# A two-layer graph kernel on one core: the first step redrawn around W2

### What does this kernel compute?

```python
# x (64,128,256), adj (64,128,128), W (256,512), W1 (512,256), W2 (256,512)
deg = adj.sum(-1, keepdims=True)
agg = einsum('bij,bjf->bif', adj, x) / maximum(deg, 1e-6)
x1  = layernorm(x + relu(concatenate([x, agg], 2) @ W.T))

H  = (adj != 0)
Dn = 1 / einsum('nce,ne->nc', H, adj[:, 0, :])      # 0 where the sum is not positive
Be = 1 / H.sum(1)
conv(v, W, b) = Dn * (H @ (Be * (H.T @ (v @ W.T)))) + b
h   = relu(conv(x1, W1, b1))                        # 512 features
h   = layernorm(h) * gamma + beta
out = layernorm(2 * x1 + conv(h, W2, b2))
```

### Which lines change?

W2's load is issued ahead of W1's, and W2 is transposed right after pair 0's adjacency, into banks 6 and 7 (before: 3 and 4). W1's transposes follow later. The y products of pair 1 move from step 1 into step 0, on each side of the turning of pair 1's adjacency. The sums over W2 come after u of pair 0, and `spread_sums` moves into step 1, behind the neighbours' products of pair 1. VectorE centres W2 and copies beta in step 1, the latter after `add_y` of pair 1. The high and the low part of W2 are made in four pieces instead of one, and pair 3's `pick` goes ahead of them on GpSimd. No product, copy or load is added or left out. In the diff, a line "..." marks what is left out.

```diff
         ps_dn = [bank[5][:, 0:2 * P], bank[0][:, 2 * P:4 * P]]
-        ps_vec, ps_b2 = bank[6][:, 0:3 * KH + KD], bank[0][:, 2 * P:4 * P]
+        ps_vec, ps_b2 = bank[6][:, 0:3 * KH + KD], bank[5][:, D:2 * D]
         ps_warm = bank[1][:, 0:P]
         ps_hub = [bank[n][:, D:2 * D].rearrange("p (g e) -> p g e", g=2) for n in (0, 5)]
-        ps_w2 = [bank[3], bank[4]]
+        ps_w2 = [bank[6], bank[7]]
         ps_cols = bank[2][:, 0:KD * P].rearrange("p (k v n) -> p k v n", k=KD, v=2)
...
                     .then_inc(s_vectors_in, 16)
-            sp.wait_ge(s_w_in[1], 16)
+            sp.wait_ge(s_w_in[2], 16)
             load_x(0, 2)
             load_adj(0, 2)
-            sp.wait_ge(s_w_in[2], 16)
+            sp.wait_ge(s_w_in[1], 16)
             load_adj(0, 3)
...
                 if is_step(i, c, 1):
-                    pool.wait_ge(s_w_hi[2], 1)
-                    low_part(w2c[LOW][:, :], w2g[:, :], w2c[HIGH][:, :], s_w_lo[2])
+                    pick(0, 3)
+                    for k in range(KH):
+                        pool.wait_ge(s_w_hi[2], k + 1)
+                        low_part(w2c[LOW][:, k], w2g[:, k], w2c[HIGH][:, k], s_w_lo[2])
                 if is_last(i, c - 1):
...
                     inverse_root(i, c - 3, rstd2[:, (c - 3) % 2], veps2, s_veps2, s_rstd2)
-                if live(i, c + 2) and later(i, c, 1):
+                if live(i, c + 2) and later(i, c, 2):
                     pick(i, c + 2)
...
             def copy_dn(c):
...
                 act.wait_ge(s_dn_ps, c + 1)
+                if c == 0:
+                    act.wait_ge(s_b2_ps, 1)
                 nc.scalar.activation(dn_wide[:, c].rearrange("p e g -> p g e"),
...
                 nc.scalar.activation(sum_cols[:, :, 1], ps_cols[:, :, 1, 0], ACT.Copy).then_inc(s_cols, 1)
+
+            def high_w2():
+
+                for k in range(KH):
+                    act.wait_ge(s_centred, k + 1)
+                    nc.scalar.activation(w2c[HIGH][:, k], w2g[:, k], ACT.Copy).then_inc(s_w_hi[2], 1)
...
                 scale_edges(0, 0)
+                copy_dn(0)
+                copy_b2()
                 copy_x_t(0, 1)
-                copy_dn(0)
-                high_parts(1, w1t, ps_z)
-                copy_b2()
                 scale_adj(0, 1)
                 copy_w2()
+                copy_yb(0, 1, 0)
                 copy_adj_t(0, 1)
+                copy_yb(0, 1, 1)
+                scale_edges(0, 1)
+                high_parts(1, w1t, ps_z)
+                copy_u(0, 0)
                 copy_sums()
-                copy_u(0, 0)
-                scale_edges(0, 1)
             def step(i, c):
...
                     return
-                if live(i, c):
-                    copy_yb(i, c, 0)
+                if live(i, c) and later(i, c, 2):
+                    for g in range(2):
+                        copy_yb(i, c, g)
                 if is_step(i, c, 1):
-                    act.wait_ge(s_centred, KH)
-                    nc.scalar.activation(w2c[HIGH][:, :], w2g[:, :], ACT.Copy).then_inc(s_w_hi[2], 1)
-                if live(i, c):
-                    copy_yb(i, c, 1)
-                if live(i, c + 1):
+                    scale_adj(i, 2)
+                    copy_x_t(i, 2)
+                    high_w2()
+                if live(i, c + 1) and later(i, c, 2):
                     copy_x_t(i, c + 1)
...
             copy_x_t(0, 0)
+            act.dma_start(w2_raw[:, :, :], w2.rearrange("(b p) f -> p b f", p=P)).then_inc(s_w_in[2], 16)
+            high_parts(0, wab, ps_z)
             act.dma_start(w1_raw[:, :, :], w1.rearrange("(b p) f -> p b f", p=P)).then_inc(s_w_in[1], 16)
-            high_parts(0, wab, ps_z)
-            act.dma_start(w2_raw[:, :, :], w2.rearrange("(b p) f -> p b f", p=P)).then_inc(s_w_in[2], 16)
             run(act, step)
...
                 add_y(0, 0)
+                low_part(x_t, ps_x_t[:, :], s_x_hi, s_x_t, 2)
                 gather(0, 0, pre1, stats1, s_pre1, s_stats1)
                 merge(0, 0, stats1, mv1, veps1, s_mv1, s_veps1)
-                low_part(x_t, ps_x_t[:, :], s_x_hi, s_x_t, 2)
+                scale_g(0, 0)
+                low_yb(0, 1, 0)
+                norm1(0, 0)
                 mark_edges(0, 2)
-                scale_g(0, 0)
-                norm1(0, 0)
+                invert_counts(0, 1)
+                low_yb(0, 1, 1)
                 low_parts(1, w1t, ps_z)
-                invert_counts(0, 1)
                 sum_adj(0, 2)
-                centre_w2()
-                copy_beta()
                 low_u(0, 0)
...
                     return
-                if live(i, c):
+                if live(i, c) and later(i, c, 2):
                     low_yb(i, c, 0)
...
                     scale_q(i, c - 2)
-                if live(i, c):
+                if live(i, c) and later(i, c, 2):
                     low_yb(i, c, 1)
...
                     scale_g(i, c)
+                if is_step(i, c, 1):
+                    centre_w2()
                 if live(i, c):
                     add_y(i, c)
+                if is_step(i, c, 1):
+                    copy_beta()
+                if live(i, c):
                     gather(i, c, pre1, stats1, s_pre1, s_stats1)
...
             def turn_w1():
+                pe.wait_ge(s_w2t, 2)
                 turn_weights(1, [(ps_z[k], [w1_raw[:, b, k * P:(k + 1) * P] for b in range(KH)]) for k in range(KD)])
...
             def turn_w2():
-                pe.wait_ge(s_pre1, 2)
+                pe.wait_ge(s_vec, 1)
                 turn_weights(2, [(ps_w2[j], [w2_raw[:, b, k * P:(k + 1) * P] for k in (2 * j, 2 * j + 1)
...
             def spread_b2():
...
                 pe.wait_ge(s_vec, 1)
-                pe.wait_ge(s_adj_hi, 1)
+                pe.wait_ge(s_picked, 2)
                 spread(ps_b2, [b2_col[:, k:k + 1] for k in range(KD)]).then_inc(s_b2_ps, 1)
...
                 turn_adj(0, 0)
+                turn_w2()
                 pe.wait_ge(s_picked, 2)
                 spread_dn(0)
-                pe.wait_ge(s_vec, 1)
-                turn_w1()
+                spread_b2()
                 neighbours(0, 0)
                 pe.wait_ge(s_dn_first, 1)
+                pe.wait_ge(s_b2_half, 1)
                 edge_products(0, 0)
-                spread_b2()
-                turn_w2()
-                pe.wait_ge(s_b2_half, 1)
+                y_product(0, 1, 0)
                 turn_adj(0, 1)
-                pe.wait_ge(s_x_t, 2)
+                y_product(0, 1, 1)
+                turn_w1()
+                move_u(0, 0)
                 sum_w2()
-                move_u(0, 0)
-                spread_sums()
...
                     return
-                if live(i, c):
+                if live(i, c) and later(i, c, 2):
                     for g in range(2):
                         y_product(i, c, g)
-                if live(i, c + 1):
+                if live(i, c + 1) and later(i, c, 2):
                     turn_x(i, c + 1)
...
                     neighbours(i, c)
+                if is_step(i, c, 1):
+                    spread_sums()
+                    turn_x(i, 2)
                 if live(i, c - 1):
...
                     if is_step(i, c, 1):
-                        pe.wait_ge(s_w_lo[2], 1)
+                        pe.wait_ge(s_w_lo[2], KH)
                     for order in LAST_ORDER if is_last(i, c - 1) else H_ORDER:
```

### Where does the old version spend its time?

The page is one execution under the profiler, slowest core; times in us unless marked ns, Lnnn a source line. Parts: engine busy times, 40 slices in busy tenths (PEclk is TensorE's granted clock), DMA queues, the critical chain, the costliest instruction groups (busy, mean ns, idle before and its releaser), DMA issues.

```text
span 423.7 us, 9393 instructions
## 1 busy us (share of the span) xinstructions
PE 411.3 (97%) x3015; PEld 382.0 (90%) x3015; DVE 383.0 (90%) x1230; ACT 286.1 (68%) x684; POOL 227.8 (54%) x332
## 2 busy tenths in 40 slices
PE   9879999999999999999999999999999999999992
PEld 7779999999999999999999899999999999999991
DVE  3898899999999999999998999999999999999885
ACT  2755667766676776667677666776766677676572
POOL 1335565446556544655655566565456656544571
PEclk9999999999999999999999999999999999999997
DMA  7431325443233433433444433324443336412002
GB/s 222 125 64 29 59 42 88 87 88 79 53 83 50 88 89 89 76 56 79 55 88 89 87 63 74 68 62 88 88 89 73 63 71 60 64 39 39 26 26 74
DMA packets 44924, 31.05 MB, mean 73 GB/s; under 512 B 6975, under 2 KB 44621, under 8 KB 44877
## 3 DMA queue, kind: packets, MB, share of 16 engines
q1 hardware_dynamic: 43372, 28.89, 34.6%
q10 hardware_dynamic: 1504, 1.57, 1.2%
HBM read 22.03 MB, written 8.42 MB: 72 GB/s over the span
## 4 chain that ended last, share of the span: by engine, by line
PE 92%; DMA 3%; DVE 2%; issue 1%; POOL 0%; ACT 0%; SPq 0%; POOLq 0%; DVEq 0%
PE bank L1045 46%; PE bank L1138 22%; PE bank L1055 7%; PE bank L1119 6%; PE bank L1020 3%; PE bank L1076 3%; PE bank L1152 2%; PE bank L1038 2%; DMA hub_sb<-in_adj_dram 2%; DMA w_raw<-in_L_gnn_W_dram 1%; PE bank L1036 1%; PE bank L963 1%; DVE w2g L627 0%; DVE w1t_low L620 0%; DVE x L756 0%
## 5 line engine op out<-in xcount | busy, mean ns | idle before, releaser
L400 POOL TENSOR_TENSOR rstd<-veps,minus_half 128x2 f32<-128x2 f32 x64 | 45.5, 711 | 110.7 <-DVE veps L706 110.7
L484 ACT ACTIVATE h<-bank,vec_cols 128x256 f32<-128x256 f32 x128 | 53.6, 469 | 47.6 <-PE bank L1045 47.6
L303 POOL TENSOR_TENSOR h_sq<-h_sq 128x256 f32<-128x256 f32 x62 | 45.0, 746 | 48.5 <-ACT h_sq L492 48.5
L1138 PE MATMUL bank<-w2c_high,h_high 128*128 128x258 f32 x256 | 68.4, 293 | 0.0
L1138 PE MATMUL bank<-w2c_low,h_high 128*128 128x258 f32 x256 | 65.6, 283 | 0.0
L711 DVE TENSOR_TENSOR h_low<-h,h_high 128x512 fp32r<-128x512 f32 x64 | 44.5, 696 | 13.9 <-ACT h_high L488 12.1
L1045 PE MATMUL bank<-u_t_high,w1t_high 128*128 128x256 f32 x256 | 50.7, 280 | 0.0
L1045 PE MATMUL bank<-u_t_high,w1t_low 128*128 128x256 f32 x256 | 50.6, 279 | 0.0
L1045 PE MATMUL bank<-u_t_low,w1t_high 128*128 128x256 f32 x256 | 50.5, 279 | 0.0
L513 ACT ACTIVATE yb_high<-bank 128x256 fp32r<-128x256 f32 x64 | 24.6, 385 | 37.3 <-PE bank L1045 33.0
L1138 PEld LDWEIGHTS bank<-w2c_high,h_high 128*128 128x128 f32 x256 | 48.5, 189 | 0.5 <-issue 0.2
(11 more groups left out here) (118 smaller groups left out, 1117.8 us busy)
## 6 DMA issues: line engine op xcount, KB each, us to landing
x_sb<-in_x_dram SPq DMA_DIRECT2D x31, 256.0 KB, 5.4
out_dram<-out_sb SPq DMA_DIRECT2D x31, 256.0 KB, 5.1
adj_sb<-in_adj_dram SPq DMA_DIRECT2D x30, 128.0 KB, 5.0
hub_sb<-in_adj_dram SPq DMA_DIRECT2D x30, 128.0 KB, 5.5
dn_wide<-dn_rows SPq DMA_DIRECT2D x30, 128.0 KB, 4.0
w_raw<-in_L_gnn_W_dram ACTq DMA_DIRECT2D x2, 512.0 KB, 4.7
w_raw<-in_L_gnn_W_dram SPq DMA_DIRECT2D x4, 128.0 KB, 3.6
dn_rows<-dn SPq DMA_DIRECT2D x30, 1.0 KB, 4.4
```

The lines of the kernel that those rows point to most:

```text
L303: nc.gpsimd.tensor_tensor(h_sq2[:, b], h_sq[:, 2 * b], h_sq[:, 2 * b + 1], ALU.add).then_inc(s_h_sq2, 1)
L400: nc.gpsimd.tensor_tensor(rstd, veps[:, :], minus_half[:, :], ALU.pow).then_inc(s_rstd, 1)
L484: nc.scalar.activation(h[:, m], z_part(i, c, m), ACT.Relu, bias=b1_col[:, m:m + 1]).then_inc(s_h, 1)
L1138: last = mm(ps_q[g][:, 0:D + 2], h_split[part][:, m, g, :], w2c[other][:, m, :], start=((part, m, other) == (HIGH, 0, HIGH)), stop=((part, ...
```

### What were the times without the change?

| | |
|---|---|
| median of 3 runs | 423.55 us (423.49 to 423.86) |
| the profiled execution | 425.55 us, span of its profile 423.7 us |
| TensorE busy in the span | 411.3 us (97%) |
| VectorE, ScalarE, GpSimd busy | 383.0, 286.1, 227.8 us |
| chain that ended last | TensorE 92%, DMA 3%, VectorE 2%, issue 1% |
| granted TensorE clock, mean | 0.994; 1.00 in each stretch up to 74 us |
| TensorE busy from 12 to 28 us, by stretches of 4 us | 3.21, 3.62, 4.00, 1.80 us |
| TensorE busy from 28 to 48 us | 20.00 of 20 us |
| longest waits of TensorE in the first 48 us | 2.2 us (yb low part), 1.0, 0.8, 0.2, 0.2 us |

### What was predicted before the run?

TensorE, without idle time from 28 us, was the bound, so the first z product's start decides; 3.4 us of new waits against 3.4 us of old ones left z within half a microsecond: 423.4 us, range 422.4 to 424.3 us.

### What happened to the run time?

Change in run time: +0.78%.

| | before | after |
|---|---|---|
| timed median | 423.52 us (423.49 to 423.86, 4 runs) | 426.67 us (426.45 to 428.03, 4 runs) |
| ratio | | 1.0078, 95% interval 1.006 to 1.0096 |
| the profiled execution | 425.55 us, span 423.7 us | 426.65 us, span 424.9 us |

The kernel became 3.15 us slower. The two profiled spans differ by only 1.2 us, so they do not account for the result. The profile after belongs to a typical execution (426.65 beside a median of 426.67). The profile before does not: its execution took 2.0 us more than the median of its kernel.

What follows compares the result with a forecast made beforehand.

Steps and rivals of the forecast that it cites:

- 3.4 us of new waits against 3.4 us of old ones: TensorE's waits ahead of pair 0's first z product: new 0.1 + 0.7 + 0.5 + 2.1 us, old 0.8, 0.2, 0.2 and 2.2.
- the largest old wait: TensorE's 2.2 us wait for y's low part, behind a 2.43 us mask on VectorE; the change was to remove it.
- The 0.15 given to a slower kernel: Chance that the whole kernel becomes slower by over 0.2%; within 0.2% had 0.58.
- within half a microsecond: Start of pair 0's first z product, 28.05 us before, was to move by less than half a microsecond.
- wait for x's low part: Pair 1's y product needs x's low part (0.69 us) behind two adds (0.76 us); TensorE idle about 0.7 us.
- wait for u's low part: Edge products wait about 0.5 us for u's low part, which comes behind W1's.
- wait for centring and beta: Ahead of z: VectorE needs some 2.7 us after the spread sums, TensorE covers little; a wait of about 2.1 us.
- The four new waits: New TensorE waits up to the first z product: 0.1, 0.7, 0.5 and 2.1 us, together 3.4 us.
- The way to the other side that I named: Two small waits do not arise, spread sums and z come over 1 us earlier: about 422.4 us; faster by over 0.2%: 0.27.

### Why was the prediction wrong?

The forecast was 423.4 us, no change, with a range of 422.4 to 424.3; measured were 426.67 us against 423.52, ratio 1.0078 (1.006 to 1.0096).

**The main cause.** The change puts the sums over W2 behind the y products of pair 1 and u of pair 0, and the spread of the sums and VectorE's centring behind the neighbours' products of pair 1. Nothing but the turning of x, some 0.6 us, is then left for TensorE while VectorE centres W2, adds y and copies beta, and the first z product, which stands behind all of that, waits 2.14 us. In a typical execution of the kernel before, the 2.9 us of y products of pair 1 covered the same work. Here are TensorE and VectorE of that execution:

```profile
21.21 0.60 PE L918 MATMUL bank<-ident,sum_cols 128*128 128x128 f32 x4
21.57 0.71 PE L1045 MATMUL bank<-wab_high,x_t_high 128*128 128x512 f32 x2
...
24.43 0.60 PE L1020 MATMUL bank<-ident,x_sb 128*128 128x128 f32 x4
...
26.19 0.40 PE L1045 MATMUL bank<-u_t_high,w1t_high 128*128 128x256 f32 x2
```

```profile
21.63 1.66 DVE L627 SCALAR_TENSOR_TENSOR w2g<-w2t,vec_cols,bank 128x256 f32<-128x256 f32 x4 [0.17 <-PE bank L918]
23.21 0.42 DVE L634 COPY beta_w<-bank 128x256 f32<-128x256 f32 x1
```

Two runs support this. With the spread put right behind the sums, and centring and beta copy ahead of pair 1's g and adds, z starts 1.89 us earlier and the kernel takes 425.31 us. With the sums in other banks, so that z need not wait for the centring, it takes 425.33 us. Each gives back 1.3 to 1.4 of the 3.15 us; the changed kernel's three smaller new waits, of 0.22, 0.72 and 0.80 us, are read from its trace, and no run takes them away by themselves.

**The step that failed: "3.4 us of new waits against 3.4 us of old ones".** The old ones were put too high. I took the largest old wait, 2.2 us for y's low part, as a part of every execution. It was a part of the one that was profiled. That one had taken 425.55 us beside a timed median of 423.55, which stood in my own table, and I did not ask why. A second profile of the unchanged kernel (execution 423.59 us, span 421.8) has no such wait: VectorE's mask of pair 3 began at 24.65 us, GpSimd's piece over W2, one instruction of 2.4 us, at 24.66, and the mask took 0.29 us. In the first profile the piece came first, by 0.11 us, and the mask took 2.43; y's low part stands behind it on VectorE. So the old waits are 0.79, 0.21 and 0.17 us, 1.17 in all, and not 3.37. Where a collision with the piece was forced, the unchanged kernel went from 423.43 to 425.26 us: a wait of this kind in every execution would have stood in the median.

The 0.15 given to a slower kernel had no mechanism beside it. And even against the first profile z is 1.16 us later and not within half a microsecond: the new waits are 0.5 us larger than the 3.4 us, and the kernel after turned pair 0's adjacency at 12.65 us against 12.07. That start, which the forecast put at nothing, differs between two executions of the unchanged kernel too (12.07 and 12.49 us).

The Trainium skill, "SBUF — State Buffer", section "Who interferes with whom", says that GpSimd and VectorE contend for one port pair. Of a VectorE operation in a two-port mode it says: "Whoever issues first gets the shared pair for the whole instruction"; and it counts among those that contend a VectorE operation with two SBUF inputs, against a GpSimd instruction that reads SBUF. These traces agree on the second kind: `dn`, two inputs from SBUF, on 128x2 elements and 0.16 us long alone, took 2.31 and 2.03 us when it started 0.08 and 0.37 us behind GpSimd's piece, and it ended within 0.02 us of the piece. `safe`, two inputs from SBUF as well, took 0.64 us where it met a shorter piece and 0.15 us at the same place in the second profile of the kernel before. `yb_low`, with one of its inputs from PSUM, took its usual time while the piece ran (0.75 us for two). The mask has one input, from SBUF, and was held too, 2.43 us; the same section counts its operation, `tensor_scalar`, among those that can take the pair in a two-port mode. In which mode it ran, no trace here shows.

**The sum, done again from typical executions of both.**

| us | before | after | predicted for after |
|---|---|---|---|
| wait for the picked adjacency | 0.79 | none | none |
| waits around W2's turning | 0.21 + 0.17 | none | none |
| wait for adj's low part | none | 0.22 | 0.1 |
| wait for x's low part | none | 0.72 | 0.7 |
| wait for u's low part | none | 0.80 | 0.5 |
| wait for centring and beta | none | 2.14 | 2.1 |
| sum | 1.17 | 3.88 | 3.4 |
| span | 421.8 | 424.9 | |

The waits differ by 2.71 us, the spans by 3.1, the timed medians by 3.15. Another 0.16 us lies at the start (pair 0's adjacency turned at 12.65 us against 12.49); 0.2 us stays unplaced.

**What held.** The forecast went by TensorE's waits up to the first z product, and these decide it: z starts 3.02 us later than in a typical execution before, and the span is 3.1 us longer. (The forecast said that TensorE is never idle behind 28 us; it waits 1.5 us near the end, for `q_sb`, in both kernels alike.) The four new waits came where they were forecast, 0.5 us larger in sum, 0.3 of that at u's low part. Had I put my 3.4 us against 1.2 us of old waits, the forecast would have been 2.2 us slower, about 425.8 us.

**GpSimd's piece cut in four.** The forecast had this as part of what takes the 2.2 us wait away. In a typical execution there is nothing to take away, and the cut alone costs: 424.18 us, ratio 1.0019 (1.001 to 1.0029). In its trace the pieces begin earlier, at 23.73 us and not 24.66, two of VectorE's small operations last 0.64 and 0.44 us, and TensorE waits 0.67 us for y's low part.

**The way to the other side that I named** was a faster kernel, in which the waits for x's and u's low parts do not arise. They did, 0.72 and 0.80 us long.

Left open: why the kernel before with the mask moved some 1.1 us earlier took 427.1 to 427.4 us in three of four executions. The profiled one took 425.59 us and shows a collision of `dn` and a wait of TensorE of 2.03 us. The three had a mean granted clock of 0.990 against its 0.995. The longest execution of the changed kernel, 428.03 us, had a lower one too, 0.991 against 0.994 in the others. No trace shows where that clock was lower, or whether it is the cause.

### What carries over to other kernels?

Compare the profiled execution's own time with the timed median before costing anything from its trace. If they differ by as much as one wait in it, that wait may be in this one execution only, and what the change removes has to be costed without it. A one-time chain that ends in a wait of the busiest engine (sum, spread, centre, copy) belongs early, with that engine's long work behind it. Moved last, it left 2.14 us of idle time here, and cutting it loose by other banks put 1.5 us of waits at its next reader.

### What did the runs show of the hardware?

- A start 0.1 us sooner or later can decide 2 us: two traces of the same kernel, of executions of 425.55 and 423.59 us, differ by whether VectorE's mask or GpSimd's 2.4 us piece started first. Of 34 further timed executions 33 took 423.11 to 423.68 us and one 425.88.
- A VectorE operation on two columns can take 2.31 us. Its own size (0.16 us) says nothing of what it costs next to GpSimd; the time left in GpSimd's instruction does. The three operations that the 2.4 us piece held ended 0.02, 0.02 and 0.14 us behind it.
- A small hold of this kind is in nearly every pair. In the typical execution of the kernel before `dn` took 0.16 us in three of its 32 instances and 0.44 to 0.45 in the other 29. Those that began at 35.17 and 47.44 us ended at 35.62 and 47.88, where GpSimd's `adj_t_low` ended at 35.60 and 47.87.
- Short pieces on GpSimd do not end this: four pieces in place of one held two operations instead of none or one, and TensorE waited 0.67 us.
